# A one-layer vision tower with experts: the end of attention reordered, its last block merged into the one before, and unread products on TensorE

### Which function is being tuned?

```python
h = tok(x)                        # einsum of sin/cos of 6 bands of (8, 3, 512, 192) with W
h = layernorm(h + attention(h))   # 12 heads of 16, 512 tokens, float32
h = layernorm(h + ffn(h))

# ffn: 8 experts, top 2, capacity 1280 rows each
probs = softmax(xf @ gate_w.T); top_p, top_i = top_k(probs, 2)
buf = zeros(E*cap + 1, D).at[safe].set(x_rep)          # rows scattered to their expert
z = rmsnorm(2 * buf) * norm_w
g, u = split(einsum('ecd,ehd->ech', z, w13))
y = buf + einsum('ech,edh->ecd', silu(g) * u, w2)
out = (cw[:, None] * y_tok).reshape(N, 2, D).sum(axis=1)   # rows gathered back, weighted, added
```

### Which lines change?

In attention: in the middle batches VectorE makes the angles of a unit in the same unit instead of one later, from the third unit on, and normalises the last quarter of the batch before (`normalise(i - 1, QUADS - 1)`) behind the angle instead of ahead of it; in the last batch it does so behind the whole first pass. In the last batch ScalarE copies the values before it issues the copies of query and key rows. The maxima are turned with a transpose instead of a product with the identity. TensorE gets 16 products ahead of the projection and 16 ahead of the transposes of the last tail, and 9 ahead of the first rows of the experts, whose results nobody reads. The third block becomes part of the second: the rows are loaded back to memory that the block has free, sums and results take the place of the kept rows, and SyncE waits for the scattered rows itself.

```diff
+EARLY_F = 3
+SPARE, SPARE_E = 16, 9
...
-        experts(nc, w13, w2, buf, ybuf, h1d, cst, firsts, h1_all, cw, gap_all, kept_all)
-        combine(nc, ybuf, out, cst, h1_all, cw)
+        experts(nc, w13, w2, buf, ybuf, h1d, out, cst, firsts, h1_all, cw, gap_all, kept_all)
...
             def attention(i, bt, nxt):                      # VectorE
-                later, coming_steps = [], []
+                later, behind = [], []
                 for g, two, some in twos(i):
...
-                    if g == 1 and not is_first(i):
-                        normalise(i - 1, QUADS - 1)
                     for part in coming:
                         part()
-                    made = steps_made(g, some)
-                    for e in coming_steps + (made[0:1] if g == 0 else []):
+                    steps = behind + steps_made(g, some)
+                    now, behind = (steps[:1], steps[1:]) if g < 2 else (steps, [])
+                    for e in now:
                         which, step = step_of(bt, nxt, e + 1)
                         if which is not None:
                             angle(which, step)
-                    coming_steps = made[1:] if g == 0 else made
-
-                for e in coming_steps:
-                    which, step = step_of(bt, nxt, e + 1)
-                    if which is not None:
-                        angle(which, step)
+                    if g == 1 and not is_first(i) and not is_last(i):
+                        normalise(i - 1, QUADS - 1)
+                if is_last(i):
+                    normalise(i - 1, QUADS - 1)
...
             def attention(i, bt, nxt):                      # ScalarE
-                if is_last(i):
-                    act.wait_ge(low_in, 3 * i + 3)
-                    for g in range(1, QUADS):
-                        for to, w, s, jh, n, src in pieces:
...
                 for g, two, some in twos(i):
                     if ("v", 0) in two:
...
+                        if is_last(i):
+                            act.wait_ge(low_in, 3 * i + 3)
+                            for g in range(1, QUADS):
+                                for to, w, s, jh, n, src in pieces:
...
             def maxima_rows(x, done):                       # TensorE
                 for t in range(TILES):
-                    last = nc.tensor.matmul(side[0:32, 1, t * P:(t + 1) * P], mx[x][:, t, :], ident, start=True, stop=True)
+                    last = nc.tensor.transpose(side[0:32, 1, t * P:(t + 1) * P], mx[x][:, t, :], ident)
...
             attention(BATCHES - 1, None, None)
+            pe.wait_ge(mlate_in, BATCHES)
             for part in tail:
+                if part in tail[0:2]:
+                    for x in range(SPARE):
+                        nc.tensor.matmul(psM[:, 0:D], ident, cst[:, 0:D], start=True, stop=True)
                 part(BATCHES - 1, BATCHES - 1)
...
             pair(E // 2 - 1, False)                         # experts, SyncE
+            for s in range(2):
+                sp.wait_ge(y_out[s], 32 * NG * E // 2)
+            for b in range(BATCHES):
+                sp.dma_start(f_of(b).rearrange("p t k d -> p t (k d)"),
+                             ybuf.rearrange("(b t p k) d -> b p t (k d)", t=TILES, p=P, k=TOPK)[b]).then_inc(got[b], 16)
+            for b in range(BATCHES):
+                sp.wait_ge(res_in, b + 1)
+                sp.dma_start(out[b].rearrange("(t p) d -> p t d", p=P), r[:, b, :, :]).then_inc(written, 16)
...
+            for x in range(SPARE_E):                        # experts, TensorE
+                nc.tensor.matmul(psY[1][:, 0:D], ident, cst[:, 0:D], start=True, stop=True)
             turn(0, 0)
```

More of the change, by code:

```diff
@@ L181, in build @@
         w2_first = flat[:, 6 * HID:6 * HID + HID // P * D].rearrange("p (c n) -> p c n", n=D)
-        firsts = (nws, w13_first, w2_first)
+        later = flat[:, 7 * HID + HID // 2:7 * HID + HID // 2 + EARLY_F * TILES * TOPK * D]
+        firsts = (nws, w13_first, w2_first, later)
         tok_attention(nc, x, fband, wtok, wqkv, wproj, gate, nw, w13, w2, consts, buf, ybuf, h1d, cst, early,
@@ L423, in _ @@
             sp.wait_ge(feat_free, BATCHES * SLOTS_F + RING_F)
-            for got, wanted in zip(firsts, (nw, w13[0], w2[0])):
+            for got, wanted in zip(firsts[0:3], (nw, w13[0], w2[0])):
                 sp.dma_start(got[:, :, :], wanted).then_inc(first_in, 16)
@@ L780, in attention @@
                                                  ).then_inc(left[place(i, u)[0]], 1)
+                        if is_last(i):
+                            act.wait_ge(low_in, 3 * i + 3)
+                            for g in range(1, QUADS):
+                                for to, w, s, jh, n, src in pieces:
+                                    if jh:
+                                        first, at = w * 64 + jh * 32 + s * HD, 64 * s + HD * n
+                                        act.dma_start(to[at:at + HD, 2 * g + jh, :].bitcast(F32),
+                                                      src[first:first + HD, g, :].bitcast(F32)).then_inc(qk_spread[g], 16)
                     for e in steps_made(g, some):
@@ L1088, in _, with experts @@
             scatter(BATCHES - 1)
-def experts(nc, w13, w2, buf, ybuf, h1d, cst, firsts, h1_all, cw, gap_all, kept_all):
+def experts(nc, w13, w2, buf, ybuf, h1d, out, cst, firsts, h1_all, cw, gap_all, kept_all):
     NG, GS = 5, 2 * P
@@ L1099, in experts @@
         sem = lambda name: ctx.enter_context(nc.semaphore(name))
-        nws, w13_first, w2_first = firsts
+        nws, w13_first, w2_first, later = firsts
         nwp = sb("nwp", [P, 3, 1])
@@ L1129, in experts @@
         z_got = [sem(f"z_got{s}") for s in range(NG)]
-        h1_got = sem("h1_got")
+        h1_got, kept_h1 = sem("h1_got"), sem("kept_h1")
         exp_in, weight_step, alone = sem("exp_in"), sem("weight_step"), sem("alone2")
@@ L1139, in experts, with f_of @@
         y_out = [sem(f"y_out{s}") for s in range(2)]
+        f_low = sb("f_low", [P, BATCHES - EARLY_F, TILES, TOPK, D])
+        f_early = later.rearrange("p (b t k d) -> p b t k d", t=TILES, k=TOPK, d=D)
+        r = h1_all[:, :, :].rearrange("p (b t) d -> p b t d", t=TILES)
+        sums = sb("sums", [P, BATCHES, TILES])
+        less = sb("less", [P, BATCHES, TILES])
+        squares = sb("squares", [P, BATCHES, TILES])
+        rstd = sb("rstd2", [P, BATCHES, TILES])
+        shift = sb("shift", [P, BATCHES, TILES])
+        got = [sem(f"got{b}") for b in range(BATCHES)]
+        sum_step, less_in, squares_in = sem("sum_step"), sem("less_in"), sem("squares_in")
+        rstd_in, pool_step, shift_in = sem("rstd2_in"), sem("pool2_step"), sem("shift_in")
+        res_in, written = sem("res_in"), sem("written")
+        def f_of(b):
+            return f_early[:, b] if b < EARLY_F else f_low[:, b - EARLY_F]
         ident = cst[:, C_ID:C_ID + P]
@@ L1182, in _ @@
             pair(E // 2 - 1, False)
+            for s in range(2):
[6 more added lines that the diff above has]
+                sp.dma_start(out[b].rearrange("(t p) d -> p t d", p=P), r[:, b, :, :]).then_inc(written, 16)
+            sp.wait_ge(written, BATCHES * 16)
         @block.tensor
@@ L1315, in _, with square @@
             leave(E // 2 - 1, PG - 1)
+            def square(b):
+                act.wait_ge(less_in, b + 1)
+                for m in range(TILES):
+                    last = nc.scalar.activation(f_of(b)[:, m, 0, :], r[:, b, m, :], ACT.Square, bias=less[:, b, m:m + 1],
+                                                accum_out=squares[:, b, m:m + 1])
+                last.then_inc(squares_in, 1)
+            square(0)
+            for b in range(BATCHES):
+                if b + 1 < BATCHES:
+                    square(b + 1)
+                act.wait_ge(shift_in, b + 1)
+                for m in range(TILES):
+                    last = nc.scalar.activation(r[:, b, m, :], r[:, b, m, :], ACT.Identity,
+                                                scale=rstd[:, b, m:m + 1], bias=shift[:, b, m:m + 1])
+                last.then_inc(res_in, 1)
         @block.vector
@@ L1409, in _ @@
             leave(E // 2 - 1, PG - 1)
+            dve.wait_ge(kept_h1, 1)
+            for b in range(BATCHES):
+                dve.wait_ge(got[b], 16)
+                for k in range(TOPK):
+                    for m in range(TILES):
+                        if k:
+                            dve.wait_ge(sum_step, b * TOPK * TILES + m + 1)
+                        nc.vector.scalar_tensor_tensor(
+                            out=r[:, b, m, :], in0=f_of(b)[:, m, k, :], scalar=cw[:, b * TILES + m, k:k + 1],
+                            in1=r[:, b, m, :], op0=ALU.mult, op1=ALU.add,
+                            accum_out=sums[:, b, m:m + 1] if k else None).then_inc(sum_step, 1)
+                dve.wait_ge(sum_step, (b + 1) * TOPK * TILES)
+                nc.vector.tensor_scalar(less[:, b, :], sums[:, b, :], -1.0 / D, None, ALU.mult).then_inc(less_in, 1)
         @block.gpsimd
```

(3 more changed lines are left out.)

### What did one profiled run look like?

How to read it: one execution, slowest core, us unless ns; L and a number is a source line. 1 busy time by engine, 2 the same in 40 slices (tenths; PEclk the granted TensorE clock), 3 DMA queues, 4 the chain that set the end, 5 groups by cost and what they waited for, 6 DMA issues and landing times. The chain is left out here.

```text
span 1521.7 us, 23794 instructions
## 1 busy us (share of the span) xinstructions
PE 1330.8 (87%) x8416; PEld 1100.2 (72%) x8416; DVE 919.5 (60%) x1606; ACT 816.9 (54%) x1270; POOL 217.9 (14%) x244
## 2 busy tenths in 40 slices
PE   7989899989989998998999899947736998999960
PEld 7988758848875884886588488613236998999960
DVE  7337637746863874685387468347625675666635
ACT  6535565465456547545754754431505665666637
POOL 0000000200120030012003001200220253222223
PEclk9989999999989999998999999975757999999985
DMA  8630011012011110201111010020106333332107
GB/s 341 267 61 16 22 32 46 30 33 51 27 42 36 50 39 17 60 12 42 42 45 42 19 45 11 24 60 23 62 32 234 107 94 109 115 103 58 51 28 246
DMA packets 66803, 105.55 MB, mean 69 GB/s; under 512 B 24689, under 2 KB 45279, under 8 KB 65202
## 3 DMA queue, kind: packets, MB, share of 16 engines
q1 hardware_dynamic: 58770, 91.06, 19.3%
q0 software_dynamic: 6912, 12.63, 2.4%
q10 hardware_dynamic: 1056, 1.00, 0.3%
HBM read 52.46 MB, written 34.68 MB: 57 GB/s over the span
## 5 line engine op out<-in xcount | busy, mean ns | idle before, releaser
L866 PE MATMUL tokacc<-wk,early 128*128 128x192 f32 x3456 | 599.1, 331 | 11.9 <-ACT early L728 10.4
L866 PEld LDWEIGHTS tokacc<-wk,early 128*128 128x128 f32 x3456 | 561.6, 191 | 49.2 <-issue 35.7
L619 DVE TENSOR_REDUCE mx<-pair 128x2 f32<-128x1024 f32 x192 | 225.9, 1217 | 92.3 <-PE pair L954 89.7
L801 ACT ACTIVATE pr<-pair 128x1024 f32<-128x1024 f32 x192 | 185.2, 1041 | 84.7 <-PE pair L995 84.5
L728 ACT ACTIVATE early<-early 128x1024 f32<-128x1024 f32 x112 | 114.5, 1022 | 188.5 <-DVE early L457 188.1
L440 DVE SCALAR_TENSOR_TENSOR early<-early,fb 128x1024 f32<-128x1024 f32 x96 | 122.6, 1277 | 110.9 <-ACT early L717 109.5
L1208 PE MATMUL psG<-zz,w13h 128*128 128x256 f32 x960 | 170.7, 286 | 0.0
L717 ACT ACTIVATE early<-early,fb 128x1024 int32<-128x1024 f32 x96 | 109.7, 1144 | 97.6 <-PE tokacc L866 92.6
L1208 PEld LDWEIGHTS psG<-zz,w13h 128*128 128x128 f32 x960 | 138.2, 192 | 0.0
L1208 PE MATMUL psG<-zz,w13l 128*128 128x256 f32 x640 | 128.9, 283 | 0.0
L954 PE MATMUL pair<-kx,qx 48*128 48x512 f32 x384 | 88.0, 501 | 37.3 <-DVE mx L619 23.7
(11 more groups left out here) (138 smaller groups left out, 1588.9 us busy)
## 6 DMA issues: line engine op xcount, KB each, us to landing
early<-in_x SPq DMA_DIRECT2D x16, 512.0 KB, 3.8
slot_rows<-pr SPq DMA_DIRECT2D x4, 1930.0 KB, 16.0
zin<-slot_rows SPq DMA_DIRECT2D x40, 193.0 KB, 2.4
pick_out<-osb SPq DMA_DIRECT2D x8, 768.0 KB, 19.1
early<-in_w SPq DMA_DIRECT2D x4, 1536.0 KB, 6.6
w13r<-in_w SPq DMA_DIRECT2D x4, 1536.0 KB, 6.9
f<-pick_out SPq DMA_DIRECT2D x8, 768.0 KB, 9.9
wk<-in_wtok SPq DMA_DIRECT2D x9, 576.0 KB, 9.8
```

Of the source, the lines that this page charges most:

```text
L619: nc.vector.tensor_reduce(mx[x][:, t, k:k + n + 1:n], p[:, :, :], AX.X, ALU.max, negate=True).then_inc(left[place(i, unit(i, ("a", u)))[0] ...
L801: nc.scalar.activation(pr[:, n % 2, 2 * j:2 * j + 2, :], p[:, :, :], ACT.Exp, scale=HD ** -0.5).then_inc(left[place(i, u)[0]], 1)
L866: last = nc.tensor.matmul(tokacc[:, t, 0:D], feat[:, slot % RING_F, m * SEQ + t * P:m * SEQ + (t + 1) * P], wk[:, kt, :], start=(slot == 0 ...
```

### What were the times without the change?

| | |
|---|---|
| time, median of 3 runs | 1523.39 us (1522.93 to 1527.37) |
| the profiled execution | 1523.59 us, span 1521.7 us |
| TensorE products, busy | 1330.8 us, 87% of the span |
| VectorE, busy | 919.5 us, 60% |
| ScalarE, busy | 816.9 us, 54% |
| embedding products, L866 | 3456, busy 599.1 us, 331 ns from start to end of one |
| granted clock, 980 to 1000, 1000 to 1020, 1020 to 1040, 1040 to 1060 us | 1.00, 0.69, 0.50, 0.50 |
| granted clock, 1080 to 1100, 1100 to 1120, 1120 to 1150 us | 0.67, 0.59, 0.50 |
| granted clock, 1150 to 1160, 1160 to 1170 us | 0.62, 1.00 |
| TensorE busy in each 130 us from 260 to 910 us | 123.1 us |

### What happened to the run time?

The edit saved 3.0% of the run time.

The kernel after takes 1478.74 us (median; 1477.3 to 1480.46) beside 1523.16 us for the kernel before on the same chip: a ratio of 0.9704, 95% interval 0.9681 to 0.9726, 44.4 us less. Predicted were 1495 us, between 1483 and 1507: the direction was right, and the gain was 1.6 times the one forecast.

The account below looks back on a forecast made before the run. The prediction took TensorE to limit the seven earlier batches and to wait at the end of attention, where the change acts. Its terms summed to 28 us: 1523.4 - 28 = 1495 us, between 1483 and 1507.

Parts of the forecast that it names:

- The order of the angles in the middle batches: Middle batches: the new order moves VectorE work that TensorE seldom waits for; minus 2 us, called the least certain term.
- Its way to a slower kernel: Seven batches: angles waiting for ScalarE hold reductions and TensorE 5 us each; 35 against 20 gained, 1538 us; slower 0.04.
- The values first: Last batch: values copied first, scores begin at about 1006.5 instead of 1020.1 us, row copies still in time; minus 12.5.
- The normalisation behind the first pass: Last batch: its 5.22 us stop of the first pass goes, perhaps 2 return at the projection; minus 3 us.
- The unread products: Last tail: sixteen fit either wait and, if they hold the clock, minus 5 us; nine before the experts, minus 1.
- The merged block: Between the last scatter's issue and the first load back, 8.3 us of landing and block change; without the change, minus 4.5.

### Why was the prediction right in direction and short by 16 us?

**Main cause of the outcome.** Two changes of order, each within one engine, made most of the 44.4 us. VectorE making the angles of a unit in the same unit, and normalising behind them, took the kernel alone from 1524.18 to 1506.59 us, 17.6 less; the angles without the normalisation's move brought 23.2 (1502.46 beside 1525.63). ScalarE copying the values before it issues row copies took it alone from 1524.18 to 1506.84 us, 17.3 less. The unread products alone brought 4.1 us. Two parts were not run alone and are known only from the traces of the kernels before and after: the merged block, 7.0 us at its place, of which 2.0 came back at the end of the span (why the end is longer was not tried), and the normalisation behind the last batch's first pass, some 4.5 us. Added up, 17.6, 17.3, 4.1, 5.0 and 4.5 make 48.5, more than the 44.4 measured: in the traces of the first two, some 3 us each are a shorter second pass of the last batch, 41.7 and 41.9 instead of 44.7 us, and this pass took from 39.5 to 45.2 us in the eight traces.

**The step that failed: "The order of the angles in the middle batches moves VectorE work that TensorE seldom waits for: minus 2".** The last batch began 13.4 us earlier in the kernel after, and 13.6 earlier with this order alone. TensorE did not wait for VectorE's angles, but for ScalarE's copy of the embedding, 17.7 us in six batches of the trace before, and that copy stood in ScalarE's order behind sines that waited for VectorE's last angles. With the angles made a unit sooner these waits were 1.4 us. Other waits grew in their place: up to the last batch, those for the exponentials from 11.9 to 19.5 us, and the projection's for the maxima from none to 10.1. So TensorE's idle time fell by only 5.1 us, from 61.3 to 56.2. The larger part, 8.5 us, is that the same 5600 records kept TensorE busy for 933.8 us instead of 942.3, at a granted clock of 0.99 instead of 0.97 from 200 us on. Before, the waits for the copy were up to 3.5 us long, and eight transposes behind one took 1.94 us, where behind a wait of 0.24 us they took 1.08; the waits that grew are at most 1.7 us each. The low clock is less frequent and not gone: in the kernel after it is 0.74 from 440 to 450 us. What moves it from trace to trace is open.

The rows that told of the copy were there: a wait of up to 3.5 us for it in each batch, and 188.5 us that ScalarE sat idle ahead of its sines, 188.1 of them for VectorE. They became 60.4 us. The prediction asked which engine TensorE waits for, and stopped one link short of the engine that this one waited for; and it counted no change of the clock in these batches. Its way to a slower kernel, angles that hold the reductions for 35 us, came as a fifth of that: waits for the maxima, the projection's among them, went from 10.9 to 18.4 us up to the last batch. Turning the maxima by transposes, the other candidate in these batches, measured 1523.46 us against 1524.18, no difference that can be told.

**The values first, minus 12.5: right.** Alone it brought the first scores 13.2 us forward, from 1020.13 to 1006.93 us, where 1006.5 was forecast; the later row copies cost one wait of 1.10 us in the kernel after. ScalarE's own rows show why it was worth so much: 24 issues held it for the 15.2 us in which the values' copy waited. The Trainium skill ("Trainium Kernel Development and Optimization", Key Constraints) says that issuing transfers from several engines saves only issue time. What issuing them from ScalarE saved elsewhere no run here tried; the trace shows what it took from ScalarE's own work.

**The normalisation behind the first pass, minus 3 (5.22 saved, 2 lost again at the projection): mis-sized.** The first pass lost 5.4 us (33.34 to 27.91), and nothing was lost again at the projection: it began 6.51 us after the second pass did, where it had been 7.22. Some 0.9 us of the 5.4 is the turning of the maxima, 1.03 instead of 1.91 us at the low clock. With only the values copied first, and the normalisation left in its place, the first pass kept its length, 33.06 us.

**The second pass of the last batch: no term at all.** It was 39.54 us in the trace after and 44.66 before. But the kernel after without unread products, the same program up to there, took 45.16 us for it, at a granted clock of 0.64 from 1040 to 1060 us where the kernel after had 1.00. So these 5 us are a matter of the clock in a stretch where TensorE waits in short pieces; what decides it was not settled, and the gain cannot be put down to a line of the change.

**The unread products, minus 6 with those of the experts: right in kind, too much.** Alone they brought 4.1 us (0.26%, interval 0.12 to 0.39). Sixteen were taken to last 2.8 us at the full clock or 4.8 at the low one; they last 5.47 at the full clock, since each is two of the records that the prediction counted. By the projection's 7.15 us for 24 records they would last an estimated 9.5 us at the low clock, so they fit into the waits only since the clock was full when they began. Projection and transposes ran at the full clock, 4.17 us instead of 7.15 and 1.05 instead of 1.91. The logits did not: 3.44 us in the kernel after and 3.58 before, since the granted clock, 0.98 from 1070 to 1080 us, is 0.50 from 1080 to 1090. The Trainium skill ("TensorE: Matmul & The Clock Gate", Part 1) says that the low clock is the default and that activity releases it. These rows agree: with products in the waits of 5.7 us the clock stays at 2.4 GHz through them, and without them the transposes took 1.91 us and the projection 7.15, or 6.46 in the kernel after without the products, wholly or mostly at 1.2 GHz. The nine ahead of the experts did not fit before the first rows: they began with the first load and lasted 4.96 us, so the first transposes began 4.85 us after that load, where before it had been 3.64. The rows' transposes then took 0.82 us instead of 1.54, and the third group's began 13.15 us after the first load instead of 13.99, 0.8 us sooner where 1 was forecast.

**The merged block, minus 4.5: near.** From the last scatter's issue to the first load it is 2.27 us instead of 9.28, 7.0 less, and the stretch behind it is 2.0 us longer. The prediction left more for the landing than the trace shows.

**The sum** of the prediction, 28 us, came out 16 us short by the medians, 18 by the two traces (46.3 us of span against 28): in these 11.4 from the angles, 1.2 from the values, 2.4 from the first pass, 5.1 from the second, 2.5 from the block, less 2.2 for the products and 2.2 at the experts and the end.

### What carries over to other kernels?

A wait must be followed through every engine that works in order: ask what stands ahead of the awaited instruction on its engine, and what that waited for, before an engine's work is called off the path. What its end is worth is read from TensorE's whole idle and busy time, and not from that one wait: here 16 us of one wait became 5 us of idle time and 8 us of clock. An engine that both copies for others and issues transfers may gain from copying first, as ScalarE did here. Unread products held TensorE's clock through waits of 5.7 us, but here 41 of them brought a quarter of a per cent, while the two changes of order brought over one per cent each.

### What was not expected of the hardware?

- Each of these float32 products is two records in the profile: 16 products stand as 32 and take 5.47 us at the full clock, 171 ns a record. They nearly fill a wait of 5.7 us, where the prediction had counted 16 records; at the low clock, at which the projection's 24 records took 7.15 us, they would not have fitted.
- Four turns of the maxima take 8 records and 1.06 us as products with the identity, and 4 records and 0.61 us as transposes. In the middle batches, where TensorE then waits for other engines, this was worth nothing that can be measured; in the last batch's first pass it took 0.9 us off.
- The same instructions of the second pass ran at a granted clock of 1.00 in one execution and 0.64 in another, 39.54 against 45.16 us, and the times of the kernel without unread products spread over 13.5 us. With such a stretch in a kernel, differences of a few us need many runs, or a part tried alone.
